# A mixture-of-experts kernel on Trainium2: three experts' second matmul as three fp16 passes, and another order of the steps

## What was changed

For experts 1, 4 and 6 of the chains 2 to 7 (18 of the 64 `down` steps) the weighed product is split by ScalarE into an fp16 high part (`high_product`) and by VectorE into an fp16 rest (`low_product`), and `down` becomes three fp16 passes: high weights by high product, low weights by high product, high weights by low product. All of w2 is split once in the same way (`high_w2` on ScalarE, `low_w2` on GpSimd). The split products have a ring of two slots. The other 46 `down` steps stay fp32. `ORDER` is a new list from its first step to its last; below stand only the ends of the old and of the new one.

```diff
--- before.py
+++ after.py
@@ -85,6 +85,9 @@
 POOL_ADDS = (2,5)
 SPREAD_RING = 3
 PIECES = 2
+SPLIT_RING = 2
+SPLIT_DOWN = ((2, 1), (2, 4), (2, 6), (3, 1), (3, 4), (3, 6), (4, 1), (4, 4), (4, 6), (5, 1), (5, 4), (5, 6), (6, 1), (6,
+              4), (6, 6), (7, 1), (7, 4), (7, 6))
 HIDDEN_RING, WEIGHED_RING = 6, 4
 BN_ACT = ((0, 1), (0, 3), (1, 0), (1, 1), (1, 2), (1, 3))
 BN_ORDER = tuple((b, j) for b in range(2) for j in range(4))
@@ -97,83 +100,89 @@
...
-    t1_rstd 1 0, t1_rstd 1 1, chosen 1 3, down 6 3, gelu 6 1, high_x2 1 3, widen 1 3, gate 1 3, up 7 2, up 7 3,
-    tilt 1 3, weights 1 3, down 6 4, up 7 4, up 7 5, weigh 5 7, round_weights 1 3, weigh 6 0, down 6 5, weigh 6
-    1, rest_weights 1 3, finish 5 0, weigh 6 2, low_x2 1 3, gelu 6 2, gelu 6 3, gelu 6 4, weigh 6 3, weigh 6 4,
-    copy_weights 1 3, weigh 6 5, weigh 6 6, residual 1 3, weigh 6 7, weigh 7 0, weigh 7 1, finish 6 0, t1_rstd 1
-    2, weigh 7 2, weigh 7 3, down 6 6, weigh 7 4, down 6 7, gelu 6 5, up 7 6, gelu 6 6, keep_weights 1 3, up 7
-    7, down 7 0, down 7 1, gelu 6 7, down 7 2, down 7 3, down 7 4, gelu 7 0, gelu 7 1, gelu 7 2, gelu 7 3, down
-    7 5, down 7 6, weigh 7 5, weigh 7 6, weigh 7 7, down 7 7, finish 7 0, gelu 7 4, gelu 7 5, gelu 7 6, t1_rstd
-    1 3, gelu 7 7
...
+    round_weights 1 3, rest_weights 1 3, low_product 5 6, gelu 6 4, weigh 6 0, weigh 6 1, weigh 6 2, t1_rstd 1
+    2, finish 5 0, copy_weights 1 3, weigh 6 3, gelu 6 5, gelu 6 6, turn_weights 1 3, low_product 6 1, weigh 6
+    4, down 5 6, down 5 7, up 6 7, up 7 0, low_product 6 4, weigh 6 5, weigh 6 6, low_product 6 6, keep_weights
+    1 3, high_product 6 1, gelu 6 7, gelu 7 0, high_product 6 4, down 6 0, down 6 1, down 6 2, high_product 6 6,
+    down 6 3, down 6 4, weigh 6 7, weigh 7 0, weigh 7 1, up 7 1, up 7 2, gelu 7 1, down 6 5, down 6 6, finish 6
+    0, up 7 3, up 7 4, gelu 7 2, low_product 7 1, gelu 7 3, gelu 7 4, weigh 7 2, weigh 7 3, weigh 7 4,
+    high_product 7 1, weigh 7 5, down 6 7, weigh 7 6, low_product 7 4, low_product 7 6, gelu 7 5, gelu 7 6,
+    weigh 7 7, up 7 5, up 7 6, down 7 0, residual 1 3, down 7 1, down 7 2, finish 7 0, up 7 7, high_product 7 4,
+    down 7 3, down 7 4, down 7 5, down 7 6, down 7 7, high_product 7 6, gelu 7 7, t1_rstd 1 3
 """
...
@@ -257,6 +266,7 @@
         b2rows = sb("b2rows", [STACK, 2])
         w1hl = sb("w1hl", [P, 2, EXPERTS, P], F16)
         w2f = sb("w2f", [P, EXPERTS, P])
+        w2hl = sb("w2hl", [P, 2, EXPERTS, P], F16)
         bnp = sb("bnp", [P, 4])
         bna = sb("bna", [P, 2, 2])
         bnv = sb("bnv", [P, 2, 5])
@@ -333,6 +343,7 @@
         spread, at = shared(arena, at, [P, SPREAD_RING, HALF * EXPERTS])
         hidden, at = shared(arena, at, [P, HIDDEN_RING, HALF])
         weighed, at = shared(arena, at, [P, WEIGHED_RING, HALF])
+        halves, at = shared(arena, at, [P, SPLIT_RING, 2 * HALF], F16)
         weights_d = nc.dram_tensor("token_weights", [CHAINS, EXPERTS, HALF], F32, kind="Internal").ap()
         assert at <= words_ab, (at, words_ab)
 
@@ -428,6 +439,8 @@
         s_spread = [[sem(f"token_weights_{i}_spread_{k}") for k in range(SPREAD_RING)] for i in range(PIECES)]
         s_weighed = sem("hidden_weighed")
         s_down = sem("down_done")
+        s_w2high, s_w2low = sem("expert_w2_high_ready"), sem("expert_w2_low_ready")
+        s_ph, s_pl = sem("product_high_ready"), sem("product_low_ready")
         s_fin = sem("half_finished")
 
         def img(pad):
@@ -446,6 +459,16 @@
         def sums_2(g, high):
 
             return g if high else LAST + g
+
+        def split_at(v):
+
+            k = SPLIT_DOWN.index((v // EXPERTS, v % EXPERTS))
+            return k, halves[:, k % SPLIT_RING, 0:HALF], halves[:, k % SPLIT_RING, HALF:]
+
+        def slot_before(k):
+
+            chain, expert = SPLIT_DOWN[k - SPLIT_RING]
+            return EXPERTS * chain + expert
 
         def quarters(bank, width):
             return lambda i: bank[:, i * width:(i + 1) * width]
@@ -653,6 +676,9 @@
                 if name == "low_w1":
                     pool.wait_ge(s_w1, 2)
                     g_.tensor_tensor(w1hl[:, 1, :, :], w1f, w1hl[:, 0, :, :], ALU.subtract).then_inc(s_w1ok, 1)
+                if name == "low_w2":
+                    pool.wait_ge(s_w2high, 1)
+                    g_.tensor_tensor(w2hl[:, 1, :, :], w2f[:, :, :], w2hl[:, 0, :, :], ALU.subtract).then_inc(s_w2low, 1)
                 if name == "window_rstd":
                     pool.wait_ge(s_var[j], b + 1)
                     g_.tensor_tensor(rstd[:, n, :], lvar[j], neg_half[:, 0:HT], ALU.pow).then_inc(s_rstd[j], 1)
@@ -859,6 +885,16 @@
                         act.wait_ge(s_down, EXPERTS * (n - 2) + 1)
                     a_.activation(cTh[:, n % 2, :], first_bank(n)[0:STACK, 0:HALF], ACT.Copy).then_inc(s_cTh, 1)
 
+                if name == "high_w2":
+                    act.wait_ge(s_w2ok, 1)
+                    a_.activation(w2hl[:, 0, :, :], w2f[:, :, :], ACT.Copy).then_inc(s_w2high, 1)
+                if name == "high_product":
+                    v = EXPERTS * b + j
+                    k, high, low = split_at(v)
+                    act.wait_ge(s_weighed, v + 1)
+                    if k >= SPLIT_RING:
+                        act.wait_ge(s_down, slot_before(k) + 1)
+                    a_.activation(high, weighed[:, v % WEIGHED_RING, :], ACT.Copy).then_inc(s_ph, 1)
                 if name == "gelu":
                     v = EXPERTS * b + j
                     act.wait_ge(s_mm1, v + 1)
@@ -1214,6 +1250,11 @@
                         dve.wait_ge(s_down, v - WEIGHED_RING + 1)
                     v_.tensor_tensor(weighed[:, v % WEIGHED_RING, :], hidden[:, v % HIDDEN_RING, :],
                                      spread[:, b % SPREAD_RING, j * HALF:(j + 1) * HALF], ALU.mult).then_inc(s_weighed, 1)
+                if name == "low_product":
+                    v = EXPERTS * b + j
+                    k, high, low = split_at(v)
+                    dve.wait_ge(s_ph, k + 1)
+                    v_.tensor_tensor(low, weighed[:, v % WEIGHED_RING, :], high, ALU.subtract).then_inc(s_pl, 1)
                 if name == "finish":
                     dve.wait_ge(s_down, EXPERTS * (b + 1))
                     dve.wait_ge(s_res, b + 1)
@@ -1447,9 +1488,19 @@
                         mm(acc[:, 0:HALF], b2hl[:, :], cTh[:, b % 2, :], start=True, stop=False)
                     if v == 0:
                         pe.wait_ge(s_w2ok, 1)
-                    pe.wait_ge(s_weighed, v + 1)
-                    mm(acc[:, 0:HALF], w2f[:, j, :], weighed[:, v % WEIGHED_RING, :], start=False,
-                       stop=(j == EXPERTS - 1)).then_inc(s_down, 1)
+                    if (b, j) in SPLIT_DOWN:
+                        k, high, low = split_at(v)
+                        if k == 0:
+                            pe.wait_ge(s_w2low, 1)
+                        pe.wait_ge(s_ph, k + 1)
+                        mm(acc[:, 0:HALF], w2hl[:, 0, j, :], high, start=False, stop=False)
+                        mm(acc[:, 0:HALF], w2hl[:, 1, j, :], high, start=False, stop=False)
+                        pe.wait_ge(s_pl, k + 1)
+                        mm(acc[:, 0:HALF], w2hl[:, 0, j, :], low, start=False, stop=(j == EXPERTS - 1)).then_inc(s_down, 1)
+                    else:
+                        pe.wait_ge(s_weighed, v + 1)
+                        mm(acc[:, 0:HALF], w2f[:, j, :], weighed[:, v % WEIGHED_RING, :], start=False,
+                           stop=(j == EXPERTS - 1)).then_inc(s_down, 1)
 
             staged(stage)
```

More of the change, by code:

```diff
@@ L99 @@
 ORDER = """
[L100 to L159, removed]
@@ L160 @@
-    down 5 0, weigh 4 1, weigh 4 2, weigh 4 3, weigh 4 4, copy_weights 1 1, up 5 6, turn_weights 1 2, down 5 1,
-    down 5 2, down 5 3, weigh 4 5, up 5 7, top 1 2, weigh 4 6, square_t1 1 2, low_x2 1 2, gelu 4 5, keep_weights
-    1 1, gelu 4 6, up 6 0, residual 1 2, turn_x2 1 3, gap 1 2, keep_probs 1 3, top_index 1 2, keep_x2 1 2,
-    chosen 1 2, weigh 4 7, high_x2 1 2, add_values 1 3, up 6 1, up 6 2, tilt 1 2, weigh 5 0, finish 4 0, gelu 4
-    7, gelu 5 0, logits 1 3, weights 1 2, gate 1 2, round_weights 1 2, gelu 5 1, gelu 5 2, gelu 5 3, up 6 3,
@@ L165 @@
-    square_t1 1 3, down 5 4, copy_weights 1 2, down 5 5, gelu 5 4, down 5 6, up 6 4, up 6 5, gelu 5 5, gelu 5 6,
-    down 5 7, up 6 6, up 6 7, keep_weights 1 2, rest_weights 1 2, turn_weights 1 3, weigh 5 1, weigh 5 2, t1_sum
-    1 3, t1_var 1 3, down 6 0, down 6 1, down 6 2, widen 1 1, widen 1 2, weigh 5 3, weigh 5 4, t1_normalise 1 3,
-    weigh 5 5, weigh 5 6, top 1 3, up 7 0, gap 1 3, gelu 5 7, gelu 6 0, top_index 1 3, up 7 1, keep_x2 1 3,
-    t1_rstd 1 0, t1_rstd 1 1, chosen 1 3, down 6 3, gelu 6 1, high_x2 1 3, widen 1 3, gate 1 3, up 7 2, up 7 3,
@@ L175 @@
-    7 5, down 7 6, weigh 7 5, weigh 7 6, weigh 7 7, down 7 7, finish 7 0, gelu 7 4, gelu 7 5, gelu 7 6, t1_rstd
-    1 3, gelu 7 7
```

(74 more changed lines are left out.)

## What the kernel has to compute

```python
logits = tokens.astype(jnp.float32) @ router_w.astype(jnp.float32).T
probs = jax.nn.softmax(logits, axis=-1)
rw, re = jax.lax.top_k(probs, TOP_K)
...
combine = jnp.zeros((N, E), tokens.dtype).at[jnp.arange(N)[:, None], re].set(rw)
out = tokens
for e in range(E):
    h = jax.nn.gelu(tokens @ w1[e] + b1[e], approximate=False)
    y = h @ w2[e] + b2[e]
    out = out + combine[:, e:e + 1] * y
```

## Where the time went without the edit

| | before |
|---|---|
| median of 3 runs | 294.61 us (293.26 to 295.49) |
| the profiled execution's own time | 295.13 us |
| span of its slowest core | 293.4 us |
| spans of the eight cores | 288.3 to 293.4 us |
| granted TensorE clock, share of full speed, each core | 0.975 to 0.994 |
| TensorE (PE) busy | 266.4 us, 91% of the span |
| VectorE (DVE) busy | 230.9 us, 79% |
| ScalarE (ACT) busy | 201.2 us, 69% |
| GpSimd (POOL) busy | 54.0 us, 18% |
| share of the chain that ended last | PE 60%, DVE 12%, DMA 9%, ACT 8%, issue 6%, POOL 4% |

### One profiled run, no edit

The page is one execution under the profiler, slowest core; times in us unless marked ns, Lnnn a source line. Parts: engine busy times, 40 slices in busy tenths (PEclk is TensorE's granted clock), DMA queues, the critical chain, the costliest instruction groups (busy, mean ns, idle before and its releaser), DMA issues.

```text
span 293.4 us, 4967 instructions; the slowest of 8 cores (288.3 to 293.4 us)
## 1 busy us (share of the span) xinstructions
PE 266.4 (91%) x1653; PEld 157.2 (54%) x1653; DVE 230.9 (79%) x573; ACT 201.2 (69%) x371; POOL 54.0 (18%) x70
## 2 busy tenths in 40 slices
PE   6499999998999999987856987999999899999976
PEld 3255555564555555546611645467676566766543
DVE  1458999998799999868999989699689377675633
ACT  1149899993579999996898499958656345555630
POOL 8200000005000000003577452410530021010000
PEclk9999999999999999999979999999999999999999
DMA  6999999100000000000000000425062415525180
GB/s 165 300 325 319 325 317 297 22 2 0 0 0 4 0 0 2 0 0 4 1 2 0 0 2 0 146 80 219 4 247 81 170 29 219 168 83 206 47 275 27
DMA packets 11786, 30.00 MB, mean 102 GB/s; under 512 B 2184, under 2 KB 5360, under 8 KB 11760
## 3 DMA queue, kind: packets, MB, share of 16 engines
q1 hardware_dynamic: 11760, 29.69, 30.8%
HBM read 27.98 MB, written 1.71 MB: 101 GB/s over the span
## 4 chain that ended last, share of the span: by engine, by line
PE 60%; DVE 12%; DMA 9%; ACT 8%; issue 6%; POOL 4%; DVEq 0%; SPq 0%; ACTq 0%; POOLq 0%
PE psX L1451 11%; PE psA L1261 9%; PE psF L1261 6%; PE psW L1261 6%; PE psX L1261 6%; DMA arena<-token_weights 4%; ACT arena L811 3%; DMA arena<-in_x_dram 3%; DMA token_weights<-arena 2%; POOL arena L495 2%; ACT arena L708 2%; PE psF L1360 2%; PE psW L1402 2%; PE psA L1395 2%; PE psA L1436 1%
## 5 line engine op out<-in xcount | busy, mean ns | idle before, releaser
L1451 PE MATMUL psX<-arena,w2f 128*128 128x392 f32 x128 | 48.2, 500 | 0.0
L708 ACT ACTIVATE arena<-arena 128x784 bf16<-128x784 f32 (+1 forms) x52 | 44.1, 847 | 0.4
L1215 DVE TENSOR_TENSOR arena<-arena 128x392 f32<-128x392 f32 x64 | 34.5, 567 | 9.9 <-DMA arena<-token_weights 6.8
L1261 PE MATMUL psA<-arena 128*128 128x392 f16 x144 | 28.4, 355 | 5.5 <-DVE arena L909 5.5
L1451 PEld LDWEIGHTS psX<-arena,w2f 128*128 128x128 f32 x128 | 22.7, 190 | 11.7 <-issue 1.4
L704 ACT ACTIVATE arena<-arena 128x784 f16<-128x784 f32 (+1 forms) x34 | 27.5, 810 | 0.4
L867 ACT ACTIVATE arena<-psX,rwT 128x392 f32<-128x392 f32 x32 | 18.7, 585 | 11.6 <-PE psX L1438 11.6
L867 ACT ACTIVATE arena<-psA,rwT 128x392 f32<-128x392 f32 x32 | 18.7, 583 | 11.1 <-PE psA L1438 7.1
L811 ACT ACTIVATE arena<-arena,bh 128x1568 f32<-128x1568 f32 x16 | 24.8, 1594 | 1.8 <-DVE arena L495 1.5
L1261 PE MATMUL psX<-arena 128*128 128x392 f16 x144 | 25.8, 333 | 0.1
L1261 PE MATMUL psF<-arena 128*128 128x392 f16 x144 | 25.8, 332 | 0.0
(11 more groups left out here) (203 smaller groups left out, 548.9 us busy)
## 6 DMA issues: line engine op xcount, KB each, us to landing
arena<-in_x_dram SPq DMA_DIRECT2D x16, 784.0 KB, 19.4
arena<-token_weights SPq DMA_DIRECT2D x16, 784.0 KB, 6.8
out_dram<-arena SPq DMA_DIRECT2D x8, 196.0 KB, 7.3
arena<-in_L_conv_w_dram SPq DMA_DIRECT2D x2, 576.0 KB, 12.8
w1f<-in_L_ffn_w_dram SPq DMA_DIRECT2D x1, 512.0 KB, 16.9
w2f<-in_L_ffn_w_dram SPq DMA_DIRECT2D x1, 512.0 KB, 16.6
token_weights<-arena SPq DMA_DIRECT2D x8, 12.2 KB
bh<-in_L_attn_bh_dram SPq DMA_DIRECT2D x4, 0.1 KB
```

The costliest lines, as they stand in the source:

```text
L708: return a_.activation(squares, v, ACT.Square, accum_out=sums[:, 1, n:n + 1])
L1215: v_.tensor_tensor(weighed[:, v % WEIGHED_RING, :], hidden[:, v % HIDDEN_RING, :], spread[:, b % SPREAD_RING, j * HALF:(j + 1) * HALF], AL ...
L1261: ins = mm(dst[:, b, 0:HALF], cw[:, c, k * P:(k + 1) * P], pad[:, b * ROWS + k // 3:b * ROWS + k // 3 + ROWS, k % 3:k % 3 + SIDE], start=( ...
L1451: mm(acc[:, 0:HALF], w2f[:, j, :], weighed[:, v % WEIGHED_RING, :], start=False, stop=(j == EXPERTS - 1)).then_inc(s_down, 1)
```

## Measured

Run time went down by 0.67%.

The changed kernel takes 292.68 us (median of 20 runs), the kernel before in the runs beside it 294.57 us (20 runs). The ratio is 0.9933 with a 95% interval of 0.9916 to 0.9951: faster by 0.7%, or 2.0 us. The forecast was 3.8 us, so the direction held and about half of the gain came. Medians are over all executions, ratios leave out single disturbed ones, such as one of these 20 at 330.03 us in which the cores of one die showed a granted clock of 0.83 to 0.87.

What follows compares the result with a forecast made beforehand. It took TensorE to set the pace where the experts run: 294.6 us, less 3.0 for shorter `down` steps and 1.5 for the order, plus 0.6 for the last `gelu`, about 290.7; predicted 290.8 us, range 286.0 to 297.0.

Steps and rivals of the forecast that it cites:

- 3.0 us from shorter matmuls: Where experts run and TensorE is full: three fp16 passes save 0.16 us per split `down`, about 3.0 us for 18.
- 1.5 us from the order: At the end: new list puts chain 6's `down` and most chain 7 `up` behind `keep_weights 1 3`, gaining 1 to 2 us.
- 0.6 us given back at the end: At the end: the last `gelu` now stands behind `high_product 7 6`, which costs about 0.6 us.
- within 1%: Whole kernel: time within 1% of the kernel before; chance 0.25.
- faster by over 1%: Whole kernel: faster than the kernel before by over 1%; chance 0.55.
- copies and subtractions fit on engines with room: ScalarE and VectorE: 18 copies and 18 subtractions, up to 10 us on either, cost only where delaying a needed `weigh` or `gelu`.
- the way to the other side that the forecast named: Split products' longer path in a ring of two: 0.35 us unfilled wait per split, 6.3 us against 4.5 saved, about 297 us.

## Review

### Why the prediction was right in direction and half wrong in size

The forecast was 290.8 us for a kernel at 294.6 us: 3.0 us from shorter matmuls, 1.5 us from the order, 0.6 us given back at the end. Measured was 292.68 us, ratio 0.9933 (0.9916 to 0.9951). That lies in the stated range, which was 11 us wide, but 0.7% is "within 1%", the case that was given 0.25, and not "faster by over 1%", which was given 0.55.

**The main cause of the measured gain is TensorE's time for the second matmul of 18 expert steps.** `down`, the second matmul, holds the engine 0.66 us in fp32 and 0.49 us as three fp16 passes, and on six of the eight cores TensorE idled at most 0.3 us between 207 and 283 us. With the new order, all 64 `down` steps in fp32 and no split work, the ratio was 1.0009 (0.9982 to 1.0036); with the 18 steps turned into three passes over constant rows, and still no copies, 0.9921 (0.9890 to 0.9952). The difference is 2.6 us. In the old order the same three passes gave 0.9930, 2.1 us. The forecast had 3.0 us from the spacing of matmuls; this term was right, a little high, by less than the intervals can tell apart.

**That copies and subtractions fit on engines with room** held for the kernel as changed: with them it ran at 0.9933, without them at 0.9921, a difference of 0.35 us that the intervals don't resolve. That the engines have room was not enough for it: it depends on where the steps stand. In the old order, each copy placed where its product had been ready, the whole split ran at 1.0119, 5.6 us slower than the passes without copies and subtractions. There a copy that waited 1.74 us held up a gelu, and TensorE stood idle 1.33 us for that gelu; between 207 and 283 us it idled 3.5 us, against 0.4 us with the passes alone. With 10 copies and 14 subtractions one or two places later it ran at 1.0027. The sum of the copies' waits is no measure of the cost: it was 10.7 us in the first placement, 3.8 us in the second and 6.1 us with the whole change, where TensorE idled 0.2 us. So the way to the other side that the forecast named, engines held up in list order by 0.35 us for each split, about 297 us in all, is real: it happened at 298.0 us, 5.6 us for 18 splits or 0.31 us each, only not in this kernel.

**The step that failed is the order's term: what the new list costs at its beginning was put at nothing.** The forecast took 1.5 us from covering the last trip of the token weights through DRAM, less 0.6 us for the last gelu, so 0.9 us of gain. Alone, the order gave 1.0009, +0.3 us with an interval that reaches from -0.5 to +1.1 us. The reading behind it was a single wait on the slowest core's page, VectorE's 4.81 us for the token weights near the end. The same question to other cores of the same execution, VectorE's waits in the last 20 us, first core 7, then core 0, core 2:

```profile
DVE arena L1215 <- DMA arena<-token_weights: 4.3, 1, 4.3
...
DVE arena L1215 <- DMA arena<-token_weights: 2.4, 1, 2.4
...
DVE arena L1215 <- PE psX L1451: 5.0, 4, 3.3
```

Only cores 4 and 7 wait over 4 us, and only there does TensorE run dry behind this wait, by less than VectorE waits: 1.0 us on core 7, and on core 4, the slowest, 1.5 us in front of the matmul that opens the sum of chain 7 (L1447), which waits for chain 6's `finish` (L1221):

```profile
PE psX L1447 <- DVE arena L1221: 1.5, 1, 1.5
```

On the core of the third row the same wait ends with TensorE, which idled 0.2 us in its last 79 us. So on six of eight cores nothing was to be covered, and on the two that were slowest in this execution 1.0 and 1.5 us. There the order did cover it: the slowest core after the change no longer shows VectorE's wait, and TensorE idles 0.5 us from 207 to 283 us on it. In the timed runs the order alone brought the slowest core nearer to the median core, from 2.45 us over it to 1.85 us, while the median core itself got 1.25 us slower. The 0.6 us to be given back did not show either: the last matmul ends 2.9 to 3.2 us before the end of the core in both kernels.

What the forecast left out is the beginning. The first expert step starts 53.3 us after the second batch norm in place of 44.7 us. TensorE idles about 1.9 us more in the first 75 us after the batch norm, compared at the same granted clock of 0.96, and expert matmuls not done there are done later, in a stretch without a gap. With the order alone the time from the second batch norm to the end of the median core is 159.7 us, 157.5 us before.

The sum by ratios is order +0.3 us, passes -2.6 us, copies and subtractions +0.35 us, together -2.0 us, which is the measured change, as each term is the difference of one kernel to the next. Only the second term is clear of its uncertainty. The terms need not add in every mixture: copies and subtractions beside fp32 `down` steps, in the new order, cost 1.4 us (1.0057 against 1.0009), but the intervals can't tell that from 0.35 us.

Open is whether the new order is needed for the split or a few better places in the old one would do: two placements were tried, at +3.5 and +0.8 us, and the difference between them shows how much one or two places matter. With the passes over constant rows and no copies, the old order is the shorter one from the second batch norm to the end of the median core, 155.8 us against 157.4 us in the new order. Which of the new list's early steps costs most was not tried either.
